# Decoder layer on one core: first tile reordered on all engines, row statistics of x taken in pairs

### What is the reference?

```python
x = x + attention(layernorm(x), w_qkv, w_proj)        # 16 heads of 32, rotary q and k
x = x + wkv(w, u, k=layernorm(x), v=ctx)              # a decaying running maximum and two scans over the 128 rows
x = x + moe(layernorm(x), Wg, W1, W2, W3)             # top 2 of 8 experts, hidden size 352
# x, ctx: (16, 128, 512) float32
```

### What does the change do?

- TensorE: the first tile has a list of its own. The v product and the turn of the second tile's x come before the turns of q and k.
- ScalarE and VectorE: the split of the first tile's x stands between the second and the third piece of the q and k weights; the second tile's statistics and normalisation come before the split of the v weights; the split of the second tile's x moves into the start.
- Groups of x: (0), (1), and then pairs of tiles, in place of (0), (1 to 3), (4 to 9), (10 to 15). From the pair (4, 5) on, VectorE takes one pair's statistics in every second round, ahead of the running maximum (`scan_max`); ScalarE makes the pair's `rstd` in the round after.
- VectorE splits the projection weights ahead of `scale_o`, not behind `gaps`.
- The load of the second tile's x is issued ahead of that of the v weights.

```diff
-        groups = [(0, 1), (1, 4), (4, 10), (10, B)]
+        groups = [(0, 1), (1, 2)] + [(a, a + 2) for a in range(2, B, 2)]
...
 # sync engine
-            sp.dma_start(wqkv_raw[:, :, 2 * D:], w_qkv[:, 2 * D:].rearrange("(k p) n -> p k n", p=P)).then_inc(wv_in, 16)
...
             x_group(1)
+            sp.dma_start(wqkv_raw[:, :, 2 * D:], w_qkv[:, 2 * D:].rearrange("(k p) n -> p k n", p=P)).then_inc(wv_in, 16)
+            x_group(2)
...
-            x_group(2)
-            x_group(3)
+            for g in range(3, len(groups)):
+                x_group(g)
...
 # tensor engine
+            def first_tile():
+                turn_x(0)
+                proj_q(0)
+                proj_k(0, 0)
+                proj_k(0, 1)
+                proj_v(0)
+                turn_x(1)
+                turn_q(0)
+                turn_k(0)
+
             def body(i, at):
-                at(0, turn_x)
+                if i == 0:
+                    first_tile()
+                    return
+                if i > 1:
+                    at(0, turn_x)
                 at(1, score)
...
 # scalar engine
+            def start_up():
+                split_qk(0)
+                split_qk(1)
+                take_x(0)
+                split_qk(2)
+                split_qk(3)
+                rstd(1)
+                split_v()
+                split_proj()
+                take_x(1)
+                take_q(0)
+                take_k(0)
+                rstd(2)
+                take_v(0)
+
             def body(i, at):
+                if i < 2:
+                    if i == 1:
+                        start_up()
+                    return
...
+                if i > 2 and i % 2 == 1 and i // 2 + 2 < len(groups):
+                    rstd(i // 2 + 2)
                 at(1, take_q)
...
-                if i == 0:
-                    split_qkv()
-                    rstd(1)
                 at(1, take_v)
                 at(2, take_o)
-                if i == 1:
-                    split_proj()
-                if i in (2, 3):
-                    rstd(i)
...
 # vector engine
             def start_up():
+                def rest_qk(k):
+                    rest(k + 1, wqkv_lo[:, k, 0:2 * D], wqkv_raw[:, k, 0:2 * D], wqkv_hi[:, k, 0:2 * D])
+
+                rest_qk(0)
+                rest_qk(1)
                 split_x(0)
-                for k in range(KD):
-                    rest(k + 1, wqkv_lo[:, k, 0:2 * D], wqkv_raw[:, k, 0:2 * D], wqkv_hi[:, k, 0:2 * D])
+                rest_qk(2)
+                rest_qk(3)
                 stats(1)
+                norm_x(1)
+                rest(KD + 1, wqkv_lo[:, :, 2 * D:], wqkv_raw[:, :, 2 * D:], wqkv_hi[:, :, 2 * D:])
                 rope_cos(0, 0, "q_ps", "ropeq_a")
                 rope_sin(0, 0, "ropeq_b")
-                rest(KD + 1, wqkv_lo[:, :, 2 * D:], wqkv_raw[:, :, 2 * D:], wqkv_hi[:, :, 2 * D:])
-                norm_x(1)
                 rope_cos(0, 1, "k_ps", "ropek_a")
                 rope_sin(0, 1, "ropek_b")
+                stats(2)
+                split_x(1)
...
                 at(0, norm_x)
-                at(1, split_x)
+                if i > 2:
+                    at(1, split_x)
...
                 at(5, take_scores)
+                if i > 1 and i % 2 == 0 and i // 2 + 2 < len(groups):
+                    stats(i // 2 + 2)
                 at(3, scan_max)
+                if i == 2:
+                    rest(KD + 2, wproj_lo, wproj_raw, wproj_hi)
                 at(2, scale_o)
                 at(3, gaps)
-                if i == 2:
-                    rest(KD + 2, wproj_lo, wproj_raw, wproj_hi)
-                    stats(2)
-                if i == 3:
-                    stats(3)
```

More of the change, by code:

```diff
@@ L153, in decoder @@
         s = {n: sem(n) for n in names}
-        x_in = [sem(f"x_in{g}") for g in range(4)]
+        groups = [(0, 1), (1, 2)] + [(a, a + 2) for a in range(2, B, 2)]
+        x_in = [sem(f"x_in{g}") for g in range(len(groups))]
         wq_in = [sem(f"wq_in{k}") for k in range(KD)]
@@ L685, in take_x, with split_qk, split_v @@
                 nc.scalar.activation(xnT_hi[:].rearrange("p k n -> p (k n)"), t0[:], ACT.Copy).then_inc(s["xhi"], 1)
-            def split_qkv():
-                for k in range(KD):
-                    act.wait_ge(wq_in[k], 16)
-                    nc.scalar.activation(wqkv_hi[:, k, 0:2 * D], wqkv_raw[:, k, 0:2 * D], ACT.Copy).then_inc(s["wsplit_act"], 1)
+            def split_qk(k):
+                act.wait_ge(wq_in[k], 16)
+                nc.scalar.activation(wqkv_hi[:, k, 0:2 * D], wqkv_raw[:, k, 0:2 * D], ACT.Copy).then_inc(s["wsplit_act"], 1)
+            def split_v():
                 act.wait_ge(wv_in, 16)
```

### Where does the old version spend its time?

One profiled execution on the slowest core, in us unless ns is written; L12 is line 12 of the kernel. 1 busy time (PEld: TensorE's weight loads), 2 busy tenths in 40 slices (PEclk: granted clock), 3 DMA queues, 4 the chain that ended last, 5 costly groups with the idle time before them and its releaser, 6 DMA issues.

```text
span 706.8 us, 15358 instructions
## 1 busy us (share of the span) xinstructions
PE 604.8 (86%) x4588; PEld 521.5 (74%) x4589; DVE 452.8 (64%) x895; ACT 364.5 (52%) x833; POOL 261.8 (37%) x255
## 2 busy tenths in 40 slices
PE   4679799999999999999864334999999999999981
PEld 3457578888878788888742333899999999999980
DVE  4564788889888888988877893435353554545330
ACT  4355577787887778888764201414242432424120
POOL 1221231233323123332221041456474855657521
PEclk9899899999999999999975555999999999999996
DMA  9600011110111111011411401456565757565442
GB/s 321 239 1 1 1 45 46 62 60 32 60 47 56 50 61 62 31 60 47 187 60 60 145 26 31 115 138 145 140 157 129 190 104 196 124 151 88 76 60 30
DMA packets 24398, 64.21 MB, mean 91 GB/s; under 512 B 2977, under 2 KB 2977, under 8 KB 22305
## 3 DMA queue, kind: packets, MB, share of 16 engines
q1 hardware_dynamic: 15984, 43.96, 18.0%
q0 software_dynamic: 8368, 19.67, 15.1%
HBM read 45.00 MB, written 18.61 MB: 90 GB/s over the span
## 4 chain that ended last, share of the span: by engine, by line
PE 77%; issue 9%; DVE 7%; DMA 3%; POOL 1%; ACT 1%; SPq 0%; POOLq 0%; DVEq 0%; ACTq 0%
PE qk_ps L396 11%; PE qk_ps L398 11%; PE qk_ps L397 10%; PE t L402 7%; PE vp L396 4%; PE vp L397 4%; PE vp L398 4%; PE att L482 4%; PE att L397 3%; PE att L398 3%; PE att L396 3%; PE att L487 3%; PE att L474 2%; PE qk_ps L402 2%; PE att L493 2%
## 5 line engine op out<-in xcount | busy, mean ns | idle before, releaser
L396 PE MATMUL qk_ps<-wbig,xnT_hi 128*128 (+1 forms) x424 | 156.1, 368 | 17.4 <-issue 14.3
L397 PE MATMUL qk_ps<-wbig,xnT_hi 128*128 (+1 forms) x424 | 148.7, 351 | 0.0
L398 PE MATMUL qk_ps<-wbig,xnT_lo 128*128 (+1 forms) x424 | 148.6, 350 | 0.0
L396 PEld LDWEIGHTS qk_ps<-wbig,xnT_hi 128*128 128x128 f32 x424 | 81.9, 193 | 24.7 <-issue 20.4
L398 PEld LDWEIGHTS qk_ps<-wbig,xnT_lo 128*128 128x128 f32 x424 | 81.7, 193 | 6.1
L248 POOL TENSOR_TENSOR yT<-num,rden 128x512 f32<-128x512 f32 x16 | 20.6, 1290 | 175.5 <-issue 143.2
L397 PEld LDWEIGHTS qk_ps<-wbig,xnT_hi 128*128 128x128 f32 x424 | 82.3, 194 | 4.3
L642 ACT ACTIVATE scratch<-att,nb 128x128 f32<-128x128 f32 x256 | 73.3, 392 | 1.9 <-DVE nb L848 1.7
L805 ACT ACTIVATE kT<-qk_ps 128x352 f32<-128x352 f32 x37 | 17.2, 465 | 102.2 <-PE qk_ps L398 102.2
L1170 DVE TENSOR_TENSOR qT<-qk_ps,kT 128x352 f32<-128x352 f32 x37 | 19.4, 525 | 75.9 <-ACT kT L805 75.9
L307 POOL DMA_INDIRECT y_out<-o_sb,ids_out x37 | 59.0, 1594 | 6.0 <-issue 5.7
(11 more groups left out here) (189 smaller groups left out, 1446.2 us busy)
## 6 DMA issues: line engine op xcount, KB each, us to landing
wraw<-w_moe SPq DMA_DIRECT2D x16, 1088.0 KB, 5.3
vT<-ctxT SPq DMA_DIRECT2D x16, 256.0 KB, 2.7
ctx_rows<-ctx SPq DMA_DIRECT2D x16, 256.0 KB, 2.9
y_out<-xres SPq DMA_DIRECT2D x16, 256.0 KB, 2.1
x3n_rows<-x3n SPq DMA_DIRECT2D x16, 256.0 KB, 2.0
xres<-x SPq DMA_DIRECT2D x2, 1536.0 KB, 13.8
scratch<-w_qkv SPq DMA_DIRECT2D x4, 512.0 KB, 7.2
scratch<-w_qkv SPq DMA_DIRECT2D x1, 1024.0 KB, 10.7
```

What stands on the lines that cost most here:

```text
L396: pe.matmul(dst, hi[:, k, :], w_hi, start=first, stop=False)
L397: pe.matmul(dst, hi[:, k, :], w_lo, start=False, stop=False)
L398: return pe.matmul(dst, lo[:, k, :], w_hi, start=False, stop=last)
```

### How fast was the old version?

| | before |
|---|---|
| time, median of 3 | 708.49 us (708.35 to 708.73) |
| the profiled execution's own time | 708.78 us |
| its span in the trace | 706.8 us |
| TensorE matmul busy | 604.8 us (86%) |
| TensorE weight load busy | 521.5 us (74%) |
| VectorE busy | 452.8 us (64%) |
| ScalarE busy | 364.5 us (52%) |
| GpSimd busy | 261.8 us (37%) |

### What was predicted before the run?

The first 80 us were taken as bound by TensorE waiting for other engines. Gains of 4.5 (first tile) + 5.0 + 3.9 (standstills) + 3.0 (slow matmuls) = 16.4 us gave 692 us, range 688 to 698.

### Did it help?

The kernel now needs 2.8% less time.

The changed kernel takes 688.81 us (688.33 to 689.76) against 708.49 us (708.35 to 708.73): ratio 0.9723, 95% interval 0.9707 to 0.974, or 19.7 us less. The profiled execution's span is 686.4 us, 20.4 us shorter. The work is the same: VectorE is busy for 452.8 us in both.

A forecast was written before the change was run, and what follows sets the result against it.

The forecast's parts named there:

- The two standstills: Second and third tile: TensorE's stalls of 5.44 and 4.29 us shrink to 0.4 us each, 5.0 and 3.9 us gained.
- The slow matmuls behind them: After each stall, six to nine matmuls at 0.43 us, not 0.23, and a first one: 1.5 us each time, 3.0 in all.
- The first tile: Start of the kernel, up to the first tile's scores: TensorE's and VectorE's new order gains 4.5 us.
- v leaving the path: First tile: without v in between, the scores could start near 27.7 us, not 31.33: 3.6 us gained.
- VectorE dropping the next tile's normalisation: First tile: the next tile's normalisation leaves the path of the k rotation, about 1 us more gained.
- The way to the other side: Rival: pairs lengthen tight rounds and the x copy delays the first tile, eating the gain: 709.5 us; slower given 0.02.
- Pairs were to lengthen the later rounds: First half of the rival, later rounds: six pairs put 1.4 us each on the path of otherwise tight rounds, 8.4 us.
- the copy of x behind the second weight piece: Second half of the rival, kernel's start: this copy delays the first tile and chills TensorE, about 9 us.

### Why was the prediction right, and which terms were too small?

The kernel went from 708.49 to 688.81 us; 692 had been forecast, with a range of 688 to 698. The direction and the mechanisms held; two terms of the sum were too small, and both misses go the same way, which is why the result lies near the lower end of the range.

**Main cause.** VectorE works in program order, and in rounds 2 and 3 it took the layernorm statistics of six tiles (3.65 us of statistics and 0.49 of aggregation) just ahead of the split of x for which TensorE's next product waits. TensorE stood still for 5.44 and 4.29 us. The second of the two places, in VectorE's timeline of the kernel before, 66 to 80 us:

```profile
72.77 3.65 DVE L821 BATCH_NORM_STATS2 bst<-xres 128x6 f32<-128x512 f32 x6
76.34 0.49 DVE L824 BATCH_NORM_AGGREGATE mv<-bst 128x2 f32<-128x6 f32 x6
...
77.18 0.68 DVE L871 TENSOR_TENSOR xnT_lo<-t,xnT_hi 128x512 fp32r<-128x512 f32 x1
```

TensorE's next product starts at 77.96 us, 0.10 us behind the end of that split. With two tiles per round, placed where VectorE idles, the waits are 0.35 and 0.33 us. With the pairs and the earlier split of the projection weights alone, and the first tile in its old order, the kernel took 695.91 us against 707.86 on the same chip: 11.95 us less. With the blocks of six put back into the changed kernel it took 701.7 us, 12.9 more; in the traces the last tile's scores start 12.6 us later, of which 1.3 us lie in a round that a longer addition on GpSimd held up. So about three fifths of the 19.7 us is this; the rest is the first tile. In the first place the projection weights' split (2.28 us) had its share: with the blocks back but the split still early, that wait was 3.57 us and not 5.44.

**The two standstills, forecast at 5.0 and 3.9 us.** They lost 5.09 and 3.96 us (0.35 and 0.33 of 5.44 and 4.29 are left). This step was right.

**The slow matmuls behind them, forecast at 1.5 us each.** Too small for the second. The rounds that hold the standstills shrank by 6.37 and 6.59 us, which leaves 1.28 and 2.63 us beside the waits. The forecast counted six to nine matmuls at 0.43 us and a first one. Behind the first standstill there were five and a first one, behind the second, which is the shorter, twelve and a first one; the granted clock was 0.52 (53.6 to 56.6 us) and 0.51 (77.9 to 83.9 us) there, the lower level. With the blocks of six put back into the changed kernel it was six and twelve. When TensorE was given 12 and 16 matmuls without use during these waits, the waits lasted as long, but the product behind them ran at 0.23 us from the start and the time fell by 3.8 us, from 701.7 to 697.91: the pace is set by what TensorE did before, and not by other engines' traffic. Why the shorter wait has the longer tail is not shown. The Trainium skill ("TensorE: Matmul & The Clock Gate", Part 1) says that the number of slow matmuls at a kernel's start changes from run to run. The traces agree: the changed kernel and three variants that keep its first product had 11, 6, 8 and 13 slow matmuls there.

**The first tile, forecast at 4.5 us.** It gained 6.50. The forecast took 3.6 us for v leaving the path, 1 us for VectorE dropping the next tile's normalisation, and 0.1 back. The changed kernel with v put back behind the turns of q and k separates TensorE's part from the rest, though not sharply: it took 692.44 us, with executions from 690.58 to 694.06. By the medians TensorE's order is worth 3.6 us, and the rest of the new start 3.5 (695.91 us with the pairs alone, 692.44 with all but TensorE's order). In the traces, of which that kernel's is its slowest execution, it takes from VectorE's first rotation to the scores 12.94 us before, 10.07 with all but TensorE's order and 5.55 with it: 2.9 us for VectorE's order, of which a first rotation that starts 0.89 us later (19.21 against 18.32) takes back a part, and 4.5 for TensorE's. So the term that was surely too low is VectorE's order with what goes with it, 2.0 to 3.5 us and not 1; TensorE's 3.6 was right by the medians and 0.9 too small by the traces. The later rotation stands on VectorE directly behind the split of the v weights (17.00 to 19.29 us), which now comes first. The earlier load of the second tile's x, and its group of one tile, were not undone alone. What the forecast missed stands in the chain of waits of the kernel before:

```profile
18.98 0.66 DVE wraw L862 x2
19.64 2.20 DVE wbig L829
21.84 1.40 DVE xn L835
23.24 0.60 DVE wraw L854
```

Between the rotation of q (first row) and that of k (last row) lay not only the normalisation (1.40 us in the chain) but also the split of the v weights (2.20 us). In the changed kernel both run while TensorE is still in the q and k products. And v there fills the time in which GpSimd finishes the rotations, and TensorE's granted clock stays at its upper level (1.00 from 16.4 to 24.7 us): all twelve matmuls of v come every 0.23 us. Before, TensorE waited for the rotations, and the first six of the twelve were slow (granted clock 0.52 from 26.7 to 29.3 us); with v put back behind the turns it was nine (0.50 from 24.8 to 28.8 us).

**The way to the other side** had two halves, and neither came. Pairs were to lengthen the later rounds by 1.4 us each; rounds take 20.72 us with and without a pair. The pair takes 1.5 us at a point where VectorE waits for ScalarE ahead of the running maximum, 1.4 and 2.1 us in two rounds of the kernel before, and where 0.65 us of waiting is left in a later round of the kernel after. Timeline of VectorE, the kernel before first, then the kernel after with a pair in that place:

```profile
116.83 1.23 DVE L909 TENSOR_TENSOR_SCAN omax<-wtab,kT 128x512 f32<-128x512 f32 x1 [2.06 <-ACT kT L653]
```

```profile
115.52 1.28 DVE L851 BATCH_NORM_STATS2 bst<-xres 128x6 f32<-128x512 f32 x2
...
117.66 1.23 DVE L939 TENSOR_TENSOR_SCAN omax<-wtab,kT 128x512 f32<-128x512 f32 x1 [0.65 <-ACT kT L668]
```

And the copy of x behind the second weight piece was to cost about 9 us; TensorE's first product starts 0.80 us later (11.62 against 10.82 us), with eleven slow matmuls where there were ten.

**Sum.** 6.5 (first tile) + 0.4 (the next round, in which TensorE no longer waits 0.36 us for the split of x) + 6.4 + 6.6 = 19.9 us, and the lead stays 19.9 us up to the scores of the last tile. Of the 3.5 us above the forecast 16.4, 2.4 are in the first tile and the round behind it, 0.9 in the slow matmuls and 0.2 in the waits.

### What carries over to other kernels?

Work for later tiles belongs on an in-order engine at the point where it would wait anyway: find the idle time that its timeline shows in brackets, and put in pieces that fit. Price a standstill of the matmul engine as the wait plus the slow matmuls behind it; here these added 1.3 to 2.6 us to waits of 4 to 5 us, and the longer wait had the smaller addition. When a piece of work is moved off a path, read the path between two of its steps in the chain and count everything that stands between them.

### What did the runs show of the hardware beyond the expected?

GpSimd's addition of 128x512 took 3.17 us when VectorE's split of 128x2048 weights ran beside it, and 1.26 to 1.30 us otherwise in the stretches read here. Here are GpSimd's timelines (start us, us), 17 to 46 us, of the kernel before,

```profile
19.79 3.17 POOL L264 TENSOR_TENSOR wraw<-wraw 128x512 f32<-128x512 f32 x1 [17.13 <-DVE wraw L862]
24.65 1.26 POOL L269 TENSOR_TENSOR wraw<-wraw 128x512 f32<-128x512 f32 x1 [1.69 <-DVE wraw L862]
```

and of the kernel with the blocks of six put back into the changed one:

```profile
30.29 1.29 POOL L264 TENSOR_TENSOR wraw<-wraw 128x512 f32<-128x512 f32 x1 [7.17 <-DVE wraw L892]
33.53 3.17 POOL L269 TENSOR_TENSOR wraw<-wraw 128x512 f32<-128x512 f32 x1 [1.95 <-DVE wraw L892]
```

The weight split was on VectorE from 19.56 to 21.84 us in the first and from 33.30 to 35.58 in the second; the long addition begins 0.23 us into it each time and ends about 1.1 us behind it, as if it had begun only then. The Trainium skill ("SBUF — State Buffer", section "SBUF: two separate sides") says that a VectorE operation with two inputs in SBUF and a GpSimd operation that reads SBUF contend for a shared pair of ports, and that the one that starts first holds it to its end while the other blocks; these rows agree. VectorE's normalisation, which overlaps the end of the first long addition, took 1.49 us in place of 0.55; by which rule is not shown. In the changed kernel all four additions of the first two tiles take 1.27 to 1.30 us. How much of the first tile's gain that alone would be was not measured apart.
